# Row attention: the output projection with its weights held, turned back afterwards, in straight code

**Trace summary.** The page is one execution under the profiler, slowest core; times in us unless marked ns, Lnnn a source line. Parts: engine busy times, 40 slices in busy tenths (PEclk is TensorE's granted clock), DMA queues, the critical chain, the costliest instruction groups (busy, mean ns, idle before and its releaser), DMA issues. The chain is left out here.

```text
span 3389.5 us, 62767 instructions
## 1 busy us (share of the span) xinstructions
PE 2331.3 (69%) x17868; PEld 1481.1 (44%) x17868; DVE 1936.6 (57%) x4611; ACT 1189.9 (35%) x2357; POOL 1439.9 (42%) x1574
## 2 busy tenths in 40 slices
PE   2645558997888877999999954554424331799990
PEld 1333335765666663333333321222223320689880
DVE  2222223336888876777777648888868883011114
ACT  0111113334666653433433446666621110122220
POOL 6777771003333323333333300000007777477771
PEclk9767769998999998999999976676655555555555
DMA  2111110111000003334443513122110000444445
GB/s 57 24 25 25 25 25 10 21 25 32 19 0 0 0 1 84 84 84 86 86 87 86 163 52 112 75 99 88 62 50 25 26 25 26 105 128 128 130 108 149
DMA packets 226577, 206.57 MB, mean 61 GB/s; under 512 B 127899, under 2 KB 171193, under 8 KB 221311
## 3 DMA queue, kind: packets, MB, share of 16 engines
q1 hardware_dynamic: 151423, 146.95, 16.9%
q0 software_dynamic: 30720, 29.62, 3.3%
q10 hardware_dynamic: 44288, 28.32, 2.9%
HBM read 159.68 MB, written 47.25 MB: 61 GB/s over the span
## 5 line engine op out<-in xcount | busy, mean ns | idle before, releaser
L264 POOL DMA_INDIRECT gath<-in_emb,rows_now x384 | 395.0, 1029 | 128.6 <-issue 128.6
L2295 POOL DMA_INDIRECT ys_dram<-y,to x320 | 314.6, 983 | 127.7 <-issue 85.7
L1252 ACT ACTIVATE gate<-ps_g 128x512 f32<-128x512 f32 (+2 forms) x352 | 210.0, 597 | 354.4 <-PE ps_u L1314 278.4
L1965 POOL DMA_INDIRECT xs_dram<-rows,slot_now x256 | 264.4, 1033 | 113.4 <-issue 112.5
L1313 PE MATMUL ps_g<-flt,dense_up 64*128 64x512 f32 x512 | 268.7, 625 | 28.3 <-DVE hid L1188 28.3
L1314 PE MATMUL ps_u<-xw,dense_up 64*128 64x512 f32 x512 | 269.4, 628 | 0.0
L1095 POOL TENSOR_TENSOR hid<-up,wide_r 126x512 f32<-126x512 f32 (+1 forms) x96 | 125.4, 1308 | 250.7 <-DVE up L1188 246.2
L1188 DVE TENSOR_TENSOR hid<-ps_u,gate 128x512 f32<-128x512 f32 x256 | 171.5, 686 | 99.7 <-ACT gate L1252 72.8
L2278 DVE COPY y<-ps_y 128x256 f32<-128x256 f32 x80 | 34.0, 425 | 330.1 <-PE ps_y L2326 325.4
L1511 POOL TENSOR_TENSOR rs<-var,half 128x16 f32<-128x16 f32 x8 | 25.0, 3129 | 360.8 <-DVE var L1666 360.8
L354 DVE COPY qk<-ps_qk 128x512 f32<-128x512 f32 (+1 forms) x68 | 44.8, 660 | 226.6 <-PE ps_qk L413 226.6
(11 more groups left out here) (379 smaller groups left out, 6364.5 us busy)
## 6 DMA issues: line engine op xcount, KB each, us to landing
wide_x<-wexp SPq DMA_DIRECT2D x64, 512.0 KB, 7.9
wide_r<-wexp SPq DMA_DIRECT2D x256, 84.0 KB
Bb<-bc_dram SPq DMA_DIRECT2D x16, 1024.0 KB, 4.6
Cb<-bc_dram SPq DMA_DIRECT2D x16, 1024.0 KB, 5.4
w<-in_moe_w ACTq DMA_DIRECT2D x160, 96.0 KB
w<-in_moe_w SPq DMA_DIRECT2D x160, 96.0 KB
xs_dram<-pad SPq DMA_DIRECT2D x8, 1320.0 KB, 16.3
x<-xs_dram SPq DMA_DIRECT2D x80, 132.0 KB
```

The costliest lines, as they stand in the source:

```text
L264: pool.indirect_dma_start(gath[:, b, n, t, :], None, a[f"emb{n + 2}"], bass.IndirectOffsetOnAxis(ap=rows_now[:, b, n, t:t + 1], axis=0), b ...
L1252: act.activation(gate[r, j % 4], ps_g[r, j % 3], ACT.Silu).then_inc(s["gated"], 1)
L1965: pool.indirect_dma_start(xs, bass.IndirectOffsetOnAxis(ap=slot_now[:, q, j, t:t + 1], axis=0), rows[:, q, j, t, :], None).then_inc(s["sca ...
L2295: pool.indirect_dma_start(ys.rearrange("p t d -> (p t) d"), bass.IndirectOffsetOnAxis(ap=to[:, b, t:t + 1], axis=0), y[:, b, t, :], None, ...
```

**Timings so far.**

| what | value |
|---|---|
| measured time, median of 3 | 3401.21 us (3393.78 to 3402.43) |
| profiled execution's own time | 3391.36 us |
| its span | 3389.5 us |
| TensorE (PE) busy in the span | 2331.3 us (69%) |
| first instruction of the stage (copy of `yt`) | 552.44 us |
| start of the stage's last instruction on VectorE | 756.61 us |

**Computes.**

```python
g = jax.nn.sigmoid(mn @ Wg + bg).reshape(N, L, H, C)     # H = 8 heads, C = 32
att = jax.nn.softmax(att, axis=1)
o = jnp.einsum('sth,tlhc->slhc', att, v) * g
h = h + o.reshape(N, L, H * C) @ Wo + bo
```

**Change tried.** The output projection is done once for a group. `wo` is now what TensorE holds, and the gated rows of the whole group (512 columns) are streamed; the product of the even positions goes to partitions 0 to 63, that of the odd ones to partitions 64 to 127, on the two column halves of the array. The result has the 64 outputs on partitions, so ScalarE copies it to SBUF and TensorE turns it back with four transposes. `og` holds two whole groups, and `ps_h` is one buffer where it was two. The loop over groups is written out in straight code on TensorE, ScalarE, VectorE and GpSimd.

```diff
--- before.py
+++ after.py
@@ -510,13 +510,16 @@
         yt = sb("yt3", [P, 2, R, P])
         v = sb("v", [P, 2, R, 2, 256])
         sig = sb("sig3", [P, 2, 2, 2, R, P])
-        og = sb("og", [P, 2, 2, 2, P])
+        og = sb("og", [P, 2, 2, 2, R, P])
+        ot = sb("ot3", [P, R * P])
         res = sb("res3", [P, 2, 2 * R, D])
         ps_p = [[kit.ps(c, f"ps_p3{x}{j}", [P, 512]) for j in range(2)] for x in range(2)]
         ps_o = [kit.ps(c, f"ps_o3{b}", [P, 2, 2, P]) for b in range(2)]
-        ps_h = [kit.ps(c, f"ps_h3{b}", [P, 2 * R, D]) for b in range(2)]
+        ps_t = kit.ps(c, "ps_t3", [P, R * P])
+        ps_h = kit.ps(c, "ps_h3", [P, 2 * R, D])
         yt_ready, proj, proj_out, o_done, og_out, h_done, h_out, stored = (
             sem(n) for n in ("yt_ready3", "proj3", "proj_out3", "o_done", "og_out", "h_done", "h_out", "stored3"))
+        ot_done, ot_out = sem("ot_done3"), sem("ot_out3")
         block = kit.block(c)
         side = (slice(0, D), slice(D, P))
 
@@ -527,12 +530,8 @@
 
         def groups(eng, step):
 
-            for g in range(-1, 1):
+            for g in range(-1, GROUPS):
                 step(g, g % 2)
-            with eng.Fori(0, (GROUPS - 2) // 2) as n:
-                for b in range(2):
-                    step(n * 2 + 1 + b, (1 + b) % 2)
-            step(GROUPS - 1, (GROUPS - 1) % 2)
 
         def there(g, n):
             return not isinstance(g, int) or 0 <= g + n < GROUPS
@@ -560,6 +559,11 @@
 
         @block.scalar
         def _(act):
+
+            def turned(g):
+                hold(act, ot_done, g + 1)
+                hold(act, h_done, g)
+                act.activation(ot[:], ps_t[:], ACT.Copy).then_inc(ot_out, 1)
 
             def step(g, b):
                 if there(g, 1):
@@ -577,15 +581,20 @@
                             else:
                                 done = act.activation(sig[:, x, half, j], ps[:].rearrange("p (i t) -> p i t", i=R), ACT.Sigmoid, bias=bg[:, half:half + 1])
                         done.then_inc(proj_out, 1)
+                        if k == 1 and there(g, -1):
+                            turned(g - 1)
+                elif there(g, -1):
+                    turned(g - 1)
 
             groups(act, step)
+            turned(GROUPS - 1)
 
         @block.vector
         def _(dve):
 
             def residual(g, b):
-                hold(dve, h_done, g * R + R)
-                dve.tensor_tensor(res[:, b], ps_h[b][:], bo[:].unsqueeze(1).to_broadcast([P, 2 * R, D]), ALU.add)
+                hold(dve, h_done, g + 1)
+                dve.tensor_tensor(res[:, b], ps_h[:], bo[:].unsqueeze(1).to_broadcast([P, 2 * R, D]), ALU.add)
                 dve.drain()
                 hh = H[:, bass.ds(g * 2 * R, 2 * R), :]
                 dve.tensor_tensor(hh, hh, res[:, b], ALU.add).then_inc(h_out, 1)
@@ -595,9 +604,10 @@
                     for i in range(R):
                         hold(dve, proj_out, g * 4 + 3)
                         hold(dve, o_done, g * R + i + 1)
-                        hold(dve, h_done, g * R + i - 1)
-                        dve.tensor_tensor(og[:, i % 2], ps_o[i % 2][:], sig[:, b, :, :, i, :], ALU.mult).then_inc(og_out, 1)
-                        if i == 1 and there(g, -1):
+                        if i == 0:
+                            hold(dve, ot_done, g - 1)
+                        dve.tensor_tensor(og[:, b, :, :, i, :], ps_o[i % 2][:], sig[:, b, :, :, i, :], ALU.mult).then_inc(og_out, 1)
+                        if i == 3 and there(g, -1):
                             residual(g - 1, (b + 1) % 2)
 
             groups(dve, step)
@@ -632,13 +642,22 @@
                                            start=True, stop=True, tile_position=(0, 32 * q), **skip)
                 mm.then_inc(o_done, 1)
 
-            def out_rows(g, b, i):
-                hold(pe, og_out, g * R + i + 1)
-                if i == 0:
-                    hold(pe, h_out, g - 1)
-                for j in range(2):
-                    for half in range(2):
-                        mm = pe.matmul(ps_h[b][:, 2 * i + j, :], og[:, i % 2, half, j, :], wo[:, half, :], start=(half == 0), stop=(half == 1), **skip)
+            def out_turned(g, b):
+
+                hold(pe, og_out, g * R + R)
+                hold(pe, ot_out, g)
+                for half in range(2):
+                    for j in range(2):
+                        mm = pe.matmul(ps_t[64 * j:64 * j + 64], wo[:, half, :], og[:, b, half, j].rearrange("p i t -> p (i t)"), start=(half == 0), stop=(half == 1),
+                                       tile_position=(0, 64 * j), **skip)
+                mm.then_inc(ot_done, 1)
+
+            def out_rows(g):
+
+                hold(pe, ot_out, g + 1)
+                hold(pe, h_out, g)
+                for i in range(R):
+                    mm = pe.transpose(ps_h[:, 2 * i:2 * i + 2, :].rearrange("p j d -> p (j d)"), ot[:, P * i:P * i + P], wts.ident[:])
                 mm.then_inc(h_done, 1)
 
             def step(g, b):
@@ -647,13 +666,14 @@
                         attend(g, b, i)
                     if there(g, 1):
                         project(g + 1, (b + 1) % 2, i, what)
-                    if there(g, 0) and i > 0:
-                        out_rows(g, b, i - 1)
                     if i == 0 and there(g, -1):
-                        out_rows(g - 1, (b + 1) % 2, R - 1)
+                        out_turned(g - 1, (b + 1) % 2)
+                    if i == 2 and there(g, -1):
+                        out_rows(g - 1)
 
             groups(pe, step)
-            out_rows(GROUPS - 1, (GROUPS - 1) % 2, R - 1)
+            out_turned(GROUPS - 1, (GROUPS - 1) % 2)
+            out_rows(GROUPS - 1)
```

**Outcome.** The edit saved 0.56% of the run time.

The changed kernel takes 3377.61 us (median of 4 runs, 3373.4 to 3380.93) against 3398.51 us for the kernel before (4 runs, 3393.78 to 3402.43). The ratio is 0.9944, with a 95% interval of 0.9928 to 0.996: 20.9 us, or 0.6%, faster. The profiled execution took 3373.4 us, 18.0 us less than that of before.

A forecast was written before the change was run, and what follows sets the result against it. TensorE's own work was taken as the bound: 4.1 us per group become 2.7 us, saving 1.4 to 1.5 us in 16 groups, 23 us; less about 1.5 us of end waits, about 22 us, giving 3379 us (3367 to 3400).

The forecast's parts named there:

- The bound: In this stage TensorE has no idle time to speak of (0.1 us before the old output matmuls), so its own work sets the time.
- the column halves run side by side: In the new streamed output projection, both column halves run together like the heads' four column quarters: 2.1 us at most per group.
- Two terms: Per group of the new output projection: streamed product 2.1 us at most, four transposes 0.6 us, 2.7 us in all.
- the free copy: ScalarE's copy of the product, 0.6 us per group, fits in its 54.8 us idle before the gates; waits placed steps behind.
- The end of the stage: After the last group, a longer chain of transposed product, copy and transposes adds about 1.5 us of waits.
- The strongest way to the other side: Column halves run serially (4.2 us with transposes, no gain), fetches stall TensorE 1 us a group: 3418 us; chance of slower 0.11.

**Why the prediction was right, and where its steps were off.**

**Main cause.** TensorE sets the time of this stage, and the old output projection was bound by its weight loads: for each 64 columns it loaded a 128x128 block. Per row pair this took 1.03 us, or 4.1 us of a group's 12.4 us. With half of the columns left out it still took 1.01 us, and the kernel 3393.93 us against 3394.97 us. The timeline of the kernel before has the eight loads of a row pair busy for 0.97 us of its 1.03 us:

```profile
655.12 0.97 PEld L641 LDWEIGHTS ps_h<-row_o,og 128*128 128x128 f32 x8 [0.76 <-issue]
```

No run changed the size of a load. The rival would be a fixed time for the issue of each matmul, and the heads speak against it: 32 of their matmul records, with loads of 128x32, take 1.01 us, which is one in 0.03 us, against one in 0.13 us here.

The change holds the small weights and streams the gated rows on two column halves at once, which takes 1.87 us, and turns the result back in 0.56 us. The group falls from 12.42 to 10.90 us and the stage from 204.9 to 182.0 us. The kernel went from 3398.51 to 3377.61 us, ratio 0.9944 (0.9928 to 0.996). The forecast took 22 us off 3401.21 us, the time of the kernel before that it had; measured were 20.9 us off 3398.51 us. That its 3379 us lies only 1.4 us from the result is partly luck, as the paragraphs below show.

**The bound was read rightly.** The profile before gave TensorE 0.1 us of idle time ahead of the old output projection, while the engines fed by it waited for it. Work taken from TensorE here had to come out of the stage's time, and it did. The Trainium skill, page "TensorE: Matmul & The Clock Gate", section "LDWEIGHTS (loading the stationary operand)", says that a load's time grows with its columns, not its rows, as columns / 1.2 ns; that is an estimate of 107 ns for 128. Eight loads with 32 streamed columns each came 126 ns apart here (1.01 us / 8), near that and a little above.

**That the column halves run side by side** was argued from the heads, whose four column quarters run together. It is what the gain rests on. With both products sent to the same half the streamed product took 3.58 us and the kernel 3403.23 us against 3394.97 us for the kernel before: turning the operands round without the two halves loses. (Both products then also go to the same partitions of PSUM; which of the two makes them follow each other was not told apart.) TensorE's work for a group was then 3.58 + 0.56 = 4.14 us, as much as in the old form, and the stage took 209.4 us against 204.9 us, since the waits described below came on top. The page "TensorEngine Tiling (Array Packing)" of the Trainium skill names this swap with two column halves for a streamed width of up to 64, under "Performance Considerations"; this case's traces agree.

**Two terms were put too large.** The streamed product and the transposes were put at 2.1 and 0.6 us, and took 1.87 and 0.56 us. So a group saves 4.14 - 2.43 = 1.71 us of TensorE's work, not 1.4 to 1.5 (4.14 is what a group of 12.42 us leaves beside four heads and four projections of 2.07 us together). For the transposes the forecast had seen four that were busy for 1.12 us ahead of the stage, and rightly set that figure aside; the reason that it didn't name is the clock. Here are two stretches of the kernel before, with the granted clock as the third number from the end:

```profile
549.22:550.34 1.12, 1.11 (x4) 0.71 (x4) 0.00 (x0) 0.00 (x0) 0.00 (x0) 0.50 0.00 0
...
560.00:660.00 100.00, 100.00 (x1500) 73.12 (x1502) 31.17 (x46) 39.53 (x68) 5.53 (x9) 1.00 0.11 19
```

Those four ran at a granted clock of 0.50 (1.2 GHz), after TensorE had stood still for 5.53 us. In the steady part, at 1.00 (2.4 GHz), four transposes were busy for 0.63 us.

**The step that failed is the free copy.** The forecast had it that ScalarE's copy of the product would cost nothing since "the waits for it are placed one or two steps behind". ScalarE takes the copy after the two gates of its step, so it ends just before the transposes are due, and the handing over then shows. The projection, the copy and the transposes' first load, in the first group and in a steady one, from the timeline of the changed kernel (start, duration):

```profile
576.53 1.13 PE L627 MATMUL ps_p<-yt,row_vg 64*128 64x512 f32 x4
...
576.88 0.60 ACT L566 ACTIVATE ot<-ps_t 128x512 f32<-128x512 f32 x1
577.59 0.42 PEld L660 LDWEIGHTS ps_h<-ident,ot 128*128 128x128 f32 x4 [0.76 <-issue]
...
663.57 1.13 PE L627 MATMUL ps_p<-yt,row_vg 64*128 64x512 f32 x4
...
663.92 0.60 ACT L566 ACTIVATE ot<-ps_t 128x512 f32<-128x512 f32 x1
664.79 0.42 PEld L660 LDWEIGHTS ps_h<-ident,ot 128*128 128x128 f32 x4 [0.91 <-issue]
```

In the first group the transposes' first load follows the copy's end by 0.11 us, and by 0.27 us in a steady one; there it comes 0.15 us later than the projection of 1.06 us ahead of it would allow (the weight loads stand still for 0.91 us in place of 0.76). The copy itself ended 0.35 + 0.60 = 0.95 us after the projection's start in both. The code differs there in one thing: the first group has no wait for the residual add of the group before, which stands between the wait for the copy and the transposes. That this second wait makes the 0.15 us was read from the code and the trace, and not tried. By these terms 1.71 - 0.15 = 1.56 us are left in a group; measured are 12.42 - 10.90 = 1.52 us.

**The end of the stage cost more than said.** The forecast had 1.5 us of extra waits after the last group. From the last gating to the end of the stage 2.8 us passed before (754.47 to 757.30) and 5.6 us after (729.25 to 734.83), partly with work that is counted in the groups above. The timeline of the changed kernel's end:

```profile
728.56 0.69 DVE L609 TENSOR_TENSOR og<-ps_o,sig 128x512 f32<-128x512 f32 x1 [0.91 <-PE ps_o L641]
...
729.55 1.94 PE L651 MATMUL ps_t<-og,row_o 128*64 128x512 f32 x8 [1.17 <-DVE og L609]
...
731.70 0.60 ACT L566 ACTIVATE ot<-ps_t 128x512 f32<-128x512 f32 x1 [5.71 <-PE ps_t L651]
...
732.60 0.63 PE L660 MATMUL ps_h<-ident,ot 128*128 128x128 f32 x4 [1.10 <-ACT ot L566]
...
734.14 0.69 DVE L600 TENSOR_TENSOR H_rows<-H_rows,res 128x512 f32<-128x512 f32 x1
```

TensorE stands still for 1.17 us for the last gated rows and 1.10 us for the copy, 2.3 us together. The sum by measured terms is 16 x 1.71 - 13 x 0.15 - 2.3 = 23.1 us, beside 22.8 us (204.86 - 182.04) in the stage; 13 is the number of steady groups whose transposes came late. The forecast's 22 us came from a saving taken too small (23 us in place of 27) and losses taken too small (1.5 us in place of 4.3), and that the two errors largely cancel is luck.

**The strongest way to the other side did not come about.** It had the column halves one after the other, and instruction fetches stalling TensorE by 1 us a group, for 3418 us. It put the serial halves at 4.2 us with the transposes; by its own terms that sum is 2 x 2.1 + 0.6 = 4.8 us, and the 4.14 us measured with both products on one half are near its figure by luck. The straight code fetched 22 packets in the stage in place of 6, yet a group took 10.90 us in straight code and with the loop put back, and the stage 182.0 and 182.1 us; with the loop put back the kernel took 3367.7 us against 3394.97 us for the kernel before, so the gain is there without straight code. The old projection in straight code had a stage of 204.9 us, as with its loop. The Trainium skill, page "Runtime: NRT & Kernel Launch", section "Instruction fetch mechanics", says that a taken branch out of the fetched window stalls an engine and that this is one reason why kernels prefer full unrolling. The same section gives TensorE room for 2048 instructions. Two groups of the new form are some 656 loads and matmuls (2 x 2624 in 16 groups), waits not counted, so by that figure this loop would fit; that is an estimate. The runs agree in that there was no stall: the stage was not longer with the loop, and the queue fetched 10 packets in place of 22. A loop too long to fit was not tried.

**Stage and kernel.** The stage gained 22.8 us and the medians 20.9 us. From the start of the next stage to the end, the unchanged code took 2627.1 us in the profile before (762.45 to 3389.5) and 2631.7 us after (739.65 to 3371.3). It took 2624.0 us with the new projection and the loop put back, 2623.2 us with the old projection in straight code and 2631.2 us with the old projection on half of the columns, so it moves by several microseconds between profiles for reasons that this change doesn't explain. What makes it move stays open.

**What to carry to other kernels.**

- Where TensorE sets the time, compare what a matmul loads with what it streams. A 128x128 load for 64 streamed columns is a load-bound matmul, and halving its columns gains nothing; hold the narrow operand and stream the wide one, and count the copy and the transposes that turn the result back.
- The turned form pays only if the narrow weights are put on different column groups, so that they run together. On one column half the stage was 4.5 us longer than with the form it replaced (209.4 against 204.9 us), and the kernel 8.3 us slower.
- Taking the loop away was worth nothing in the stage, in both forms. For a loop like this one, keep it, unless the trace shows a gap at its jumps.

**What was not expected of the hardware.**

- 16 groups in straight code fetched 20 instruction packets more than the loop (26 against 6 with the old projection), while the row stores used the DMA engines, and TensorE showed no gap for them.
- Two passes on different column halves overlap almost fully, more closely than the forecast's 2.1 us: eight records of 512 columns took 1.87 us on two halves and 3.58 us on one, a factor of 1.91.
- Four 128x128 transposes were busy for 1.12 us at a granted clock of 0.50, after TensorE had stood still for 5.53 us, and for 0.63 us at 1.00. A duration is only worth carrying over to another stage together with its clock.
